# A decoder layer on one core: VectorE takes mLSTM's scaling and residual, with filled matmul columns and thinner loads

## The chip, the cores and the metric

One core of a Trainium2 chip runs the whole program; the other cores are idle. The metric is the device time of one execution in microseconds (us), as the median of several. Engines are named TensorE (PE in the profile, PEld for its weight loads), VectorE (DVE), ScalarE (ACT), GpSimd (POOL) and SyncE (SP). SyncE computes nothing here; it issues most of the transfers. The granted clock is the share of 2.4 GHz at which TensorE was let run: 1.00 or 0.50 (1.2 GHz).

## What is computed

The input is `x`, 8 sequences of 256 tokens of 256 numbers, in fp32 throughout. Three residual steps follow each other:

```python
x = x + attn(layernorm(x))                       # linear attention with gates, 16 heads of 16
x = x + mlstm(layernorm(x), ctx, ctx, ..., hops) # 8 heads of 32
x = x + moe(x)                                   # 8 experts, each token goes to its best 2
```

The change lies in the last two. The mLSTM's tail and the router's head, cut to what matters:

```python
log_D = tril(lfm) + ig                           # decay between two tokens, masked
D = exp(log_D - max(log_D))                      # the running maximum comes from a scan
C = (q @ k.T / sqrt(32) + k_hop) * D             # k_hop: q against a gathered position table
h = (C / (max(|sum(C)|, exp(-max)) + 1e-6)) @ v
hn = (h - mean(h)) / sqrt(var(h) + 1e-5)         # per head
x = x + hn * (1 + ln_w) + ln_b
logits = layernorm(x) * rn_g @ router_w.T + ...  # 8 experts, the best 2, softmax of the two
out = x + sum over the two of weight * (gelu(ln_e(x) @ w1[e] + b1[e]) @ w2[e] + b2[e])
```

## The kernel before, in words

The program is a row of stages, each a block with one instruction stream per engine. Semaphores order the streams, and every engine runs its own stream strictly in the written order. SP's queue too: a wait of SP holds up every transfer written behind it.

- **Attention** (to about 207 us) and the **hop stage** (to about 430 us). The second gathers rows of the position table, turns them on TensorE (L911, 128 columns) and multiplies them with the queries (L939, mostly 128 columns). A side chain of VectorE computes the running maximum `r_M` of the log decay for 64 rows (head and sequence) of 256 tokens and copies its second half behind it, so that 384 columns go to `run_max` in DRAM.
- **mLSTM** (about 430 to 536 us). A unit `u` is four heads of one sequence `b = u // 2`; there are 16 units and 8 sequences. Per unit: SP broadcasts the maxima of four heads to all partitions in `Dm` (L1115, one of four buffers, 4 x 384 columns), GpSimd masks two 128-column parts of it (`mask`, L1150), ScalarE makes exponentials (`decay`, L1302 and L1303), TensorE the scores into PSUM (L1208, L1211), VectorE adds the hop products from PSUM and SBUF (`add`, L1372 and L1375) and weighs the sum by `Dm` (`weigh`, L1381), TensorE multiplies with the values (L1226, L1228). Every second unit ScalarE copies a finished sequence out of PSUM (`evict`, L1311) and squares it, VectorE computes the norm (`spread`, L1387 to L1393), ScalarE the inverse deviation, VectorE multiplies it in (`scale`, L1400), and GpSimd (`residual`) multiplies by `1 + ln_w` (L1157) and adds the result to the tokens `X` (L1160), each 128x512. On VectorE the order in an even unit is add, weigh, spread and in an odd one add, weigh, scale. `router_weights` (L1438, L1439) stands behind unit 0. SP's stream loads two of the experts' `w2` (1 MB each) behind the `run_max` loads 2 and 3, the `w1` of one expert (two halves of 512 KB) with every second unit from 4 on, and the rest behind the last unit.
- **Tail and logits** (to about 566 us). For each sequence VectorE takes row moments (L1413, L1420), ScalarE the inverse deviation, VectorE the hidden rows (`hidden_rows`, L1426); TensorE turns them (L1238), ScalarE copies, TensorE multiplies with the router's 8 columns (`logits`, L1249) and VectorE adds the bias (L1432). Hidden rows go to DRAM.
- **Routing** (to about 603 us). VectorE picks the two best experts (L1692 to L1703); TensorE counts (L1595, L1596); VectorE works out a slot for each of the 4096 token and expert pairs, and which tile of 128 slots it is in (`load`, L1728, 32 x 39 columns). GpSimd multiplies that by the token number (L1558), VectorE by the pair's weight (L1744), `one_hot` (L1738) makes the place within the tile in four groups, and 32 matmuls of 2 x 39 columns (L1603) sum both into a table of token and weight per slot. Meanwhile SP loads the remaining five `w2`, `b2` broadcast to all partitions, and stores `X` to `out`.
- **Tiles** (to the end). 39 tiles of 128 slots: GpSimd fetches token rows (L1562), TensorE turns them (L1611) and multiplies twice (L1622, L1631), ScalarE applies gelu (L1674), VectorE the biases and weights, GpSimd adds the result to `out` in DRAM (L1582).

The functions that the change touches:

## Time and profile before

| | us |
|---|---|
| median of 3 runs | 905.29 (904.6 to 907.27) |
| the profiled execution | 907.76 |
| its span, first to last instruction | 905.9 |
| TensorE busy | 760.0 (84%) |
| VectorE busy | 413.6 (46%) |
| ScalarE busy | 349.3 (39%) |
| GpSimd busy | 446.1 (49%) |

The mean granted clock of TensorE is 0.905. A share of the span is a mean over stages with quite different limits, so the stretches count, not the sum. An engine's busy time holds no waits; what ended an idle stretch stands in brackets behind the instruction that followed it. On TensorE an fp32 product of two 128-partition operands shows as two records, a transpose as one.

### The profile page before, as it was taken

The numbers are of one execution on the slowest core, as the hardware profiler recorded it, in microseconds if no ns is written. First come the engines' busy times: TensorE is split into PE (matmuls) and PEld (weight loads), VectorE is DVE, ScalarE is ACT, GpSimd is POOL, SyncE is SP. The second block draws the span as 40 slices with busy tenths as digits, with TensorE's granted clock in tenths as the row PEclk, the third lists the DMA queues.
The fourth block names the chain that finished last, engine by engine and source line by source line (L and its number), as shares of the span: only waits on it lengthen the run. The fifth ranks groups of instructions, "written<-read, shape, count | busy, mean of one in ns | idle before, by whom it ended". The sixth has DMA issues, their size and how long they took to land. (4 is left out here: it accounts for less than half of the span.)

```text
span 905.9 us, 17229 instructions
## 1 busy us (share of the span) xinstructions
PE 760.0 (84%) x5884; PEld 697.5 (77%) x5885; DVE 413.6 (46%) x962; ACT 349.3 (39%) x874; POOL 446.1 (49%) x513
## 2 busy tenths in 40 slices
PE   4888888863999999777678768279999999999993
PEld 2677777643999999776668768279999999999992
DVE  2456656543455444211458885813333333333330
ACT  1333333215255444221466743005444444444430
POOL 5556555521777777775246631113444444444442
PEclk9999999985899999878689995559999999999998
DMA  8233333310333633332898952931222222222221
GB/s 277 71 96 99 101 93 111 90 34 18 98 100 100 183 104 100 105 103 78 266 252 236 263 153 99 283 115 24 36 39 35 35 39 36 35 35 35 41 30 18
DMA packets 75286, 92.01 MB, mean 102 GB/s; under 512 B 11936, under 2 KB 65504, under 8 KB 75104
## 3 DMA queue, kind: packets, MB, share of 16 engines
q0 software_dynamic: 19824, 43.93, 20.2%
q1 hardware_dynamic: 54048, 46.05, 17.2%
q10 hardware_dynamic: 1360, 1.31, 0.4%
q8 instruction: 34, 0.56, 0.2%
q14 instruction: 20, 0.16, 0.1%
HBM read 79.76 MB, written 11.50 MB: 101 GB/s over the span
## 5 line engine op out<-in xcount | busy, mean ns | idle before, releaser
L282 POOL DMA_INDIRECT G<-in_rpe,hopi x239 | 233.8, 978 | 129.5 <-issue 48.0
L1622 PEld LDWEIGHTS ps<-G,QT 128*128 128x128 f32 x1248 | 148.0, 195 | 1.9
L1622 PE MATMUL ps<-G,QT 128*128 128x128 f32 x1248 | 148.1, 278 | 0.0
L1674 ACT ACTIVATE G<-ps,U 128x128 f32<-128x128 f32 x312 | 84.9, 383 | 164.0 <-PE ps L1622 164.0
L1631 PE MATMUL ps<-G 128*128 x624 | 141.8, 380 | 1.2 <-DVE G L1806 1.2
L1631 PEld LDWEIGHTS ps<-G 128*128 128x128 f32 x624 | 115.5, 190 | 16.1 <-issue 1.6
L939 PE MATMUL ps<-U,PET 128*128 128x128 f32 (+3 forms) x768 | 105.6, 284 | 1.2 <-DVE U L1016 1.2
L911 PE MATMUL ps<-cst,G 128*128 128x128 f32 x478 | 79.1, 291 | 26.9 <-DMA G<-in_rpe,hopi 16.5
L939 PEld LDWEIGHTS ps<-U,PET 128*128 128x128 f32 x768 | 99.4, 202 | 1.5 <-ACT PET L969 1.4
L818 DVE COPY PET<-ps 128x512 f32<-128x512 f32 x64 | 44.0, 691 | 121.9 <-PE ps L911 121.9
L911 PEld LDWEIGHTS ps<-cst,G 128*128 128x128 f32 x478 | 60.4, 155 | 30.1 <-DMA G<-in_rpe,hopi 19.2
L969 ACT ACTIVATE PET<-ps 128x512 f32<-128x512 f32 (+1 forms) x65 | 38.2, 592 | 117.1 <-PE ps L911 116.7
L1582 POOL DMA_INDIRECT out<-G,slots x39 | 67.4, 1728 | 22.3 <-issue 22.3
L1562 POOL DMA_INDIRECT G<-hidden_rows,slots x39 | 39.7, 1019 | 39.9 <-DVE U L1759 19.5
L1226 PE MATMUL ps<-PET,G 128*128 128x99 f32 x256 | 44.7, 302 | 15.4 <-ACT G L1311 12.0
L1659 ACT ACTIVATE QT<-U 128x1024 f32 x39 | 43.1, 1107 | 28.4 <-DVE U L1759 28.4
L1777 DVE TENSOR_SCALAR G<-ps,U 128x128 f32<-128x128 f32 x78 | 28.4, 406 | 53.0 <-PE ps L1611 53.0
L1226 PEld LDWEIGHTS ps<-PET,G 128*128 128x128 f32 x256 | 39.1, 219 | 16.9 <-issue 10.4
L1587 POOL TENSOR_TENSOR U<-cst 128x1 f32<-128x1 f32 x39 | 7.4, 189 | 90.5 <-DMA out<-G,slots 90.5
L1150 POOL TENSOR_SCALAR_AFFINE_SELECT G<-G 128x512 f32<-128x512 f32 x32 | 27.1, 868 | 49.0 <-DMA G<-run_max 49.0
L681 DVE TENSOR_TENSOR U<-ps,cst 128x1024 f32<-128x1024 f32 x32 | 38.3, 1219 | 19.3 <-PE ps L445 18.9
L1765 DVE TENSOR_SCALAR QT<-U 128x1024 f32 x39 | 27.3, 701 | 32.1 <-issue 26.8
(231 smaller groups left out, 1211.8 us busy)
## 6 DMA issues: line engine op xcount, KB each, us to landing
G<-run_max SPq DMA_DIRECT2D x16, 768.0 KB, 7.8
G<-in_w SPq DMA_DIRECT2D x8, 1024.0 KB, 11.2
U<-in_w SPq DMA_DIRECT2D x16, 512.0 KB, 8.1
G<-in_rpe,hopi POOLq DMA_INDIRECT x239, 2.8
U<-in_ctx SPq DMA_DIRECT2D x8, 256.0 KB, 3.1
hidden_rows<-QT SPq DMA_DIRECT2D x8, 256.0 KB, 2.1
out<-X SPq DMA_DIRECT2D x1, 2048.0 KB
tokens_kept<-X SPq DMA_DIRECT2D x7, 256.0 KB, 2.1
```

Source lines behind the costliest of these rows:

```text
L282: pool.indirect_dma_start(out=dst, out_offset=None, in_=rpe_d, in_offset=bass.IndirectOffsetOnAxis(ap=hopi[:, n:n + 1], axis=0)) \
L681: nc.vector.tensor_tensor(am[c][:, j], s, tri.unsqueeze(1).unsqueeze(1).to_broadcast([P, 4, 2, P]), ALU.mult).then_inc(am_r, 1)
L818: copy(PET[:, q % NPT, 0:w], bank(turn_bank(q), 512)[:, 0:w]).then_inc(pet_r[q % 2], 1)
L911: mm = pe.transpose(o[:, n % 2, j, :], src[:, j * P:(j + 1) * P], ident)
L939: mm = pe.matmul(o, pet[:, n % 2, j, :], rhs, start=True, stop=True, skip_group_check=True)
L1226: pe.matmul(o, Dm[u % ND][:, hh, c * P:(c + 1) * P], v[0], start=True, stop=(c == 0), skip_group_check=True)
L1562: pool.indirect_dma_start(out=z_in[u], out_offset=None, in_=z_dram, in_offset=bass.IndirectOffsetOnAxis(ap=tokg[:, u:u + 1], axis=0)) \
L1582: pool.indirect_dma_start(out=out_d, out_offset=bass.IndirectOffsetOnAxis(ap=tok[:, u:u + 1], axis=0), in_=ysb[u], in_offset=None, bounds_ ...
L1622: mm = pe.matmul(bank(1 + 2 * u + c // 4, 4, P)[:, c % 4], w1c[u][:, k, c], hT[u][:, k, :], start=(k == 0), stop=(k == KC - 1))
L1631: mm = pe.matmul(bank(7, 2, D)[:, u], gel[u][:, c, :], w2s[:, one(e), c, :].rearrange("p o n -> p (o n)"), start=(c == 0), stop=(c == NI - 1))
L1659: nc.scalar.activation(w1c[u][:, 1], w1_of(e, 1), ACT.Copy) \
L1674: ins = nc.scalar.activation(gel[u][:, c, :], bank(1 + 2 * u + c // 4, 4, P)[:, c % 4], ACT.Gelu, bias=b1c[u][:, c:c + 1])
```

## The change

1. `run_max` in DRAM and each load of it shrink from 384 to 256 columns a head. The copy on VectorE goes; GpSimd's first mask now reads the columns 128 to 255 of `Dm` and writes 256 to 383, its second works in place on the first 128.
2. The `w2` loads of experts 0 to 2 stand behind the last `run_max` load. The two halves of an expert's `w1` go with two successive units.
3. GpSimd's `residual` goes. VectorE does both of its operations right behind `scale`, each waiting for the one before. `scale` no longer waits for the tokens of two sequences earlier.
4. `router_weights` moves from behind unit 0 to behind unit 6.
5. The logits multiply by the router's 8 columns repeated 16 times (128 columns); the bias is added to the first copy.
6. In the routing a third plane of `load` holds the mark itself. VectorE makes both products, before the first one-hot; the pair weights are computed earlier, ahead of the wait for the counts; the sums have 3 x 39 columns. The constants for token and padding numbers follow.
7. TensorE gets filler products of 512 columns into a PSUM bank that nobody reads: 8 ahead of the routing sums, 4 behind them.
8. `b2` lies where the third plane was and is loaded once the sums are done; it has a semaphore of its own, for which VectorE waits ahead of the tiles.

```diff
-        m_dram = nc.dram_tensor("run_max", [R, S + P], F32).ap()
+        m_dram = nc.dram_tensor("run_max", [R, S], F32).ap()
...
-                        nc.vector.tensor_copy(r_M[:, S:S + P], r_M[:, P:S]).then_inc(r_M_r, 1)
-                        nc.vector.tensor_tensor(r_ml, r_F, r_M[:, 0:S], ALU.add)
+                        nc.vector.tensor_tensor(r_ml, r_F, r_M, ALU.add)
...
-                    sp.dma_start(Dm[u % ND], m.rearrange("o h s -> (o h) s").partition_broadcast(P)).then_inc(nm_ld[u % ND], 16)
+                    sp.dma_start(Dm[u % ND][:, :, 0:S], m.rearrange("o h s -> (o h) s").partition_broadcast(P)).then_inc(nm_ld[u % ND], 16)
...
-                    if u in (2, 3):
-                        load_w2(sp, u - 2)
-                    elif u % 2 == 0:
-                        sp.wait_ge(add_r, u - 2)
-                        load_w1(sp, u // 2 - 2)
-                load_w2(sp, 2)
+                    if u >= 4:
+                        e = u // 2 - 2
+                        sp.wait_ge(add_r, 2 * e + 2)
+                        load_w1(sp, e, u % 2)
+                for e in range(NEARLY):
+                    load_w2(sp, e)
...
-                    for base, step, d in ((0, -1, Dm[u % ND][:, :, 0:P]), (1 - P, 1, Dm[u % ND][:, :, S:S + P])):
-                        ins = nc.gpsimd.affine_select(d, d, pattern=[[0, XC], [1, P]], compare_op=ALU.is_ge, fill=never,
+                    d = Dm[u % ND]
+                    for base, step, dst, src in ((1 - P, 1, d[:, :, S:S + P], d[:, :, P:S]), (0, -1, d[:, :, 0:P], d[:, :, 0:P])):
+                        ins = nc.gpsimd.affine_select(dst, src, pattern=[[0, XC], [1, P]], compare_op=ALU.is_ge, fill=never,
...
-                def residual(b):
-                    pool.wait_ge(hn_r, b + 1)
-                    h = hn[b % 2].rearrange("p c h d -> p c (h d)")
-                    nc.gpsimd.tensor_tensor(h, h, lnwb.unsqueeze(1).to_broadcast([P, 2, D]), ALU.mult).then_inc(w_r, 1)
-                    pool.wait_ge(w_r, b + 1)
-                    xt = X[:, 2 * b:2 * b + 2, :]
-                    nc.gpsimd.tensor_tensor(xt, xt, h, ALU.add).then_inc(x2_r, 1)
...
-                            mm = pe.matmul(bank(7 - b % 2, 2, E)[:, c], zs[b % NZ][:, k, c * P:(c + 1) * P], rwp[:, k, :],
+                            mm = pe.matmul(bank(7 - b % 2, 2, NRP, E)[:, c], zs[b % NZ][:, k, c * P:(c + 1) * P],
+                                           rwp[:, k, :].unsqueeze(1).to_broadcast([P, NRP, E]),
...
-                    if b >= 2:
-                        dve.wait_ge(x2_r, b - 1)
+                    if b == 0:
+                        dve.wait_ge(w_one, 1)
...
+                    dve.wait_ge(hn_r, b + 1)
+                    nc.vector.tensor_tensor(h, h, lnwb.unsqueeze(1).to_broadcast([P, 2, D]), ALU.mult).then_inc(w_r, 1)
+                    dve.wait_ge(w_r, b + 1)
+                    nc.vector.tensor_tensor(xt, xt, h, ALU.add).then_inc(x2_r, 1)
...
-                    if u == 0:
+                    if u == 6:
                         router_weights()
...
+                sp.wait_ge(filled_full, 1)
+                sp.dma_start(b2bc.rearrange("p e d -> p (e d)"), b2_d.rearrange("e d -> (e d)").partition_broadcast(P)) \
+                    .then_inc(b2_ld, 16)
...
-                pool.wait_ge(in_tile, 1)
-                nc.gpsimd.tensor_tensor(load[:, 0], load[:, 1], tok_id.unsqueeze(2).to_broadcast([P, 2 * T, NT]), ALU.mult) \
-                    .then_inc(ids_r, 1)
...
+                def keep_going(n):
+                    for _ in range(n):
+                        pe.matmul(bank(3, 512), ident, X[:, 0:2, :].rearrange("p t d -> p (t d)"), start=True, stop=True)
...
-                pe.wait_ge(ids_r, 1)
+                keep_going(8)
                 pe.wait_ge(wts_r, 1)
                 for k in range(2 * T):
                     if k % NPOS == 0:
                         pe.wait_ge(pos_r, k // NPOS + 1)
-                    mm = pe.matmul(bank(2, 2, NT), posh[:, k, :], load[:, :, k, :], start=(k == 0), stop=(k == 2 * T - 1))
+                    mm = pe.matmul(bank(2, NPL, NT), posh[:, k, :], load[:, :, k, :], start=(k == 0), stop=(k == 2 * T - 1))
                 mm.then_inc(filled_full, 1)
+                keep_going(4)
...
-                one_hot(0)
-                one_hot(1)
-                dve.wait_ge(ids_r, 1)
-                nc.vector.tensor_tensor(load[:, 1], load[:, 1], pair_w.unsqueeze(2).to_broadcast([P, 2 * T, NT]), ALU.mult) \
+                dve.wait_ge(in_tile, 1)
+                nc.vector.tensor_tensor(load[:, 1], load[:, 0], tok_id.unsqueeze(2).to_broadcast([P, 2 * T, NT]), ALU.mult)
+                nc.vector.tensor_tensor(load[:, 2], load[:, 0], pair_w.unsqueeze(2).to_broadcast([P, 2 * T, NT]), ALU.mult) \
                     .then_inc(wts_r, 1)
-                one_hot(2)
-                one_hot(3)
+                for g in range(2 * T // NPOS):
+                    one_hot(g)
...
                 fetch_index(2, 0)
+                dve.wait_ge(b2_ld, 16)
```

## Rows read from the trace of the kernel before

**Rows 1.** Windows: stretch, length, busy of PE, PEld, DVE, ACT, POOL; clock, DMA share, GB/s.

```profile
482.00:532.00 50.00, 39.51 (x413) 36.80 (x412) 44.35 (x55) 36.03 (x96) 30.12 (x25) 1.00 0.94 258
566.00:605.00 39.00, 15.91 (x71) 15.09 (x72) 22.70 (x54) 3.50 (x4) 4.29 (x3) 0.50 0.72 228
605.00:905.90 300.90, 286.17 (x1948) 268.98 (x1948) 99.58 (x304) 120.06 (x349) 126.13 (x190) 0.98 0.21 33
```

**Rows 2.** Costliest groups: busy us, mean ns, idle before them, what ended it.

```profile
L1150 POOL TENSOR_SCALAR_AFFINE_SELECT G<-G 128x512 f32<-128x512 f32 x32 | 27.1, 868 | 49.0 <-DMA G<-run_max 49.0
```

**Rows 3.** Timeline of VectorE in the mLSTM: start, length, instruction, idle before it.

```profile
459.23 0.18 DVE L1387 SCALAR_TENSOR_TENSOR G<-G 128x16 f32<-128x16 f32 x1 [4.99 <-ACT G L1311]
461.40 1.22 DVE L1372 TENSOR_TENSOR G<-ps,U 128x1024 f32<-128x1024 f32 x1
...
531.64 1.22 DVE L1372 TENSOR_TENSOR G<-ps,U 128x1024 f32<-128x1024 f32 x1
```

**Rows 4.** VectorE's groups by line, 461.4 to 531.64 us, columns as in rows 2.

```profile
L1381 DVE TENSOR_TENSOR G<-G 128x1536 f32<-128x1536 f32 x12 | 22.2, 1850 | 0.4
...
L1400 DVE TENSOR_TENSOR G<-G 128x512 f32<-128x512 f32 x6 | 5.4, 902 | 0.0
...
L1389 DVE SCALAR_TENSOR_TENSOR G<-G 128x16 f32<-128x16 f32 x6 | 2.5, 420 | 0.2
...
L1387 DVE SCALAR_TENSOR_TENSOR G<-G 128x16 f32<-128x16 f32 x6 | 1.8, 299 | 9.1 <-ACT G L1311 9.1
```

**Rows 5.** Single lines: shortest, median and longest in ns, first and last start.

```profile
L1381 DVE TENSOR_TENSOR G<-G x16: 1757/1759/2366, 441.5 to 533.5; 128x1536 f32<-128x1536 f32 x16
L1400 DVE TENSOR_TENSOR G<-G x8: 655/685/1120, 464.9 to 542.9; 128x512 f32<-128x512 f32 x8
L1150 POOL TENSOR_SCALAR_AFFINE_SELECT G<-G x32: 627/637/2155, 437.3 to 525.1; 128x512 f32<-128x512 f32 x32
L1372 DVE TENSOR_TENSOR G<-ps,U x16: 1210/1218/1224, 438.1 to 531.6; 128x1024 f32<-128x1024 f32 x16
```

**Rows 6.** VectorE's groups by line, 430 to 461.4 us: the router's weights.

```profile
L1438 DVE TENSOR_SCALAR GT<-cst,PET 128x128 f32<-128x128 f32 x2 | 0.5, 273 | 0.0
```

**Rows 7.** Timeline of VectorE in the tail and the logits.

```profile
544.32 2.06 DVE L1426 TENSOR_SCALAR QT<-X,U 128x256 f32<-128x256 f32 x2
...
547.14 0.71 DVE L1426 TENSOR_SCALAR QT<-X,U 128x256 f32<-128x256 f32 x2
...
565.52 0.17 DVE L1432 TENSOR_TENSOR U<-ps,PET 128x16 f32<-128x16 f32 x1 [1.53 <-PE ps L1249]
```

**Rows 8.** Windows: two blocks of logits, and the hop stage's start.

```profile
548.91:553.82 4.91, 4.91 (x26) 4.91 (x26) 3.30 (x18) 2.19 (x6) 0.00 (x0) 0.50 0.31 101
...
230.00:232.00 2.00, 2.00 (x12) 2.00 (x11) 1.03 (x4) 0.43 (x1) 1.63 (x2) 0.50 0.41 90
232.00:234.00 2.00, 2.00 (x20) 2.00 (x19) 0.69 (x1) 0.39 (x1) 1.39 (x3) 1.00 0.54 156
```

**Rows 9.** Timeline of the routing and the first tiles.

```profile
570.78 0.64 PE L1596 MATMUL ps<-PET,cst 128*128 128x128 f32 x2
...
576.71 1.46 DVE L1728 TENSOR_TENSOR G<-cst,PET 128x1248 f32<-128x1248 f32 x1
...
580.60 2.36 DVE L1738 TENSOR_TENSOR QT<-cst,PET 128x1024 f32<-128x1024 f32 x2
...
584.43 13.91 PE L1603 MATMUL ps<-G,QT 128*128 128x78 f32 x64 [13.02 <-DVE G L1744]
...
603.03 0.66 PE L1611 MATMUL ps<-cst,G 128*128 128x128 f32 x2 [4.69 <-issue]
...
605.34 9.96 PE L1622 MATMUL ps<-G,QT 128*128 128x128 f32 x64
...
618.81 3.73 PE L1622 MATMUL ps<-G,QT 128*128 128x128 f32 x32
```

**Rows 10.** DMA issues: count, KB each, median us from issue to landing.

```profile
G<-in_b SPq DMA_DIRECT2D x1, 1024.0 KB, 4.9
```

More of the change, by code:

```diff
@@ L786, in build @@
         r_t, r_l, r_F, r_a = [E1[0:R, k * S:(k + 1) * S] for k in range(4)]
-        r_ml, r_M = U[0:R, KH_W:KH_W + S], U[0:R, KH_W + S:KH_W + 2 * S + P]
-        r_rev, r_one = U[0:R, KH_W + 2 * S + P:KH_W + 2 * S + 2 * P], ones[0:R, 0:1].to_broadcast([R, S])
-        m_dram = nc.dram_tensor("run_max", [R, S + P], F32).ap()
+        r_ml, r_M = U[0:R, KH_W:KH_W + S], U[0:R, KH_W + S:KH_W + 2 * S]
+        r_rev, r_one = U[0:R, KH_W + 2 * S:KH_W + 2 * S + P], ones[0:R, 0:1].to_broadcast([R, S])
+        m_dram = nc.dram_tensor("run_max", [R, S], F32).ap()
         q_v, q_a, side_cp = sem("q_v"), sem("q_a"), sem("side_cp")
@@ L879, in _ @@
             def _(sp):
-                sp.wait_ge(r_M_r, 2)
+                sp.wait_ge(r_M_r, 1)
                 sp.dma_start(m_dram, r_M).then_inc(r_dma, 16)
@@ L1092, in build, with load_w1 @@
         w2s = KH[:, 0:E * (I // P) * D].rearrange("p (e n d) -> p e n d", e=E, n=I // P)
-        def load_w1(sp, e):
-            for k in range(KC):
-                sp.dma_start(w1s[:, k, :, e], w1_d[e, k * P:(k + 1) * P].rearrange("p (c n) -> p c n", n=P)).then_inc(f_wt, 16)
+        def load_w1(sp, e, k):
+            sp.dma_start(w1s[:, k, :, e], w1_d[e, k * P:(k + 1) * P].rearrange("p (c n) -> p c n", n=P)).then_inc(f_wt, 16)
         def load_w2(sp, e):
@@ L1127, in _ @@
                         context(u // 2 + 1)
-                    if u in (2, 3):
-                        load_w2(sp, u - 2)
-                    elif u % 2 == 0:
-                        sp.wait_ge(add_r, u - 2)
-                        load_w1(sp, u // 2 - 2)
-                load_w2(sp, 2)
+                    if u >= 4:
[4 more added lines that the diff above has]
+                    load_w2(sp, e)
                 for e in range(NUNIT // 2 - 2, E):
                     sp.wait_ge(add_r, 2 * e + 2)
-                    load_w1(sp, e)
+                    for k in range(KC):
+                        load_w1(sp, e, k)
                 sp.wait_ge(m_ld, 16 * 5)
@@ L1172, in _ @@
                     mask(u)
-                    if u >= 5 and u % 2 == 1:
-                        residual((u - 5) // 2)
-                residual(B - 2)
-                residual(B - 1)
             @block.tensor
@@ L1493, in build @@
         f_ch, f_df, f_ex, f_pk, f_ps = sem("f_ch"), sem("f_df"), sem("f_ex"), sem("f_pk"), sem("f_ps")
-        in_tile, ids_r, wts_r, pos_r, filled_full, tok_r = (
-            sem("in_tile"), sem("ids_r"), sem("wts_r"), sem("pos_r"), sem("filled_full"), sem("tok_r"))
-        f_st = sem("f_st")
+        in_tile, wts_r, pos_r, filled_full, tok_r = (
+            sem("in_tile"), sem("wts_r"), sem("pos_r"), sem("filled_full"), sem("tok_r"))
+        f_st, b2_ld = sem("f_st"), sem("b2_ld")
         NI = I // P
@@ L1503, in build @@
         ysb = [cg(D) for _ in range(2)]
-        shared = RING[:, 0:cg.at]
         b2bc = cg(E, D)
-        load = shared[:, 0:2 * 2 * T * NT].rearrange("p (a k n) -> p a k n", a=2, n=NT)
+        NPL = 3
+        load = RING[:, 0:NPL * 2 * T * NT].rearrange("p (a k n) -> p a k n", a=NPL, n=NT)
         w1c = [QT[:, u].rearrange("p b s -> p (b s)").rearrange("p (k c n) -> p k c n", k=KC, n=P) for u in range(2)]
@@ L1634, in down @@
                     mm.then_inc(Y_full, 1)
-                pe.wait_ge(f_wt, 16 * (4 + 3 * E))
+                pe.wait_ge(f_wt, 16 * (3 + 3 * E))
                 turn_z(0, 0, 0)
@@ L1662, in _ @@
                 act.preload_act_table(ACT.Gelu)
-                act.wait_ge(f_wt, 16 * (4 + 3 * E))
+                act.wait_ge(f_wt, 16 * (3 + 3 * E))
                 act.wait_ge(tok_r, 1)
@@ L1703, in _ @@
                 nc.vector.tensor_tensor(M2, M2, M1, ALU.subtract).then_inc(f_df, 1)
+                dve.wait_ge(f_ex, 1)
+                link(nc.vector.tensor_scalar(PR, M2, 1.0, None, ALU.add))
+                link(nc.vector.reciprocal(pair_w[:, 0:T], PR))
+                link(nc.vector.tensor_tensor(pair_w[:, T:2 * T], M2, pair_w[:, 0:T], ALU.mult))
                 dve.wait_ge(f_ps, 1)
@@ L1727, in _ @@
                 link(nc.vector.tensor_tensor(first_of, slot_f, pos, ALU.subtract))
-                nc.vector.tensor_tensor(load[:, 1], first_slot.unsqueeze(1).to_broadcast([P, 2 * T, NT]),
+                nc.vector.tensor_tensor(load[:, 0], first_slot.unsqueeze(1).to_broadcast([P, 2 * T, NT]),
                                         first_of.unsqueeze(2).to_broadcast([P, 2 * T, NT]), ALU.is_equal).then_inc(in_tile, 1)
-                dve.wait_ge(f_ex, 1)
-                link(nc.vector.tensor_scalar(PR, M2, 1.0, None, ALU.add))
-                link(nc.vector.reciprocal(pair_w[:, 0:T], PR))
-                link(nc.vector.tensor_tensor(pair_w[:, T:2 * T], M2, pair_w[:, 0:T], ALU.mult))
                 dve.wait_ge(z_st, 16 * (B + 1))
```

26 lines of the change are left out of this document (13 added, 13 removed).

## The prediction

> **What bounds the kernel now.** I read the busy time by stretch first. In the expert tiles after 605 us TensorE is busy 286.17 of 300.90 us at a granted clock of 0.98 [rows 1]: nothing in the change touches a tile, so that third of the span moves in time and keeps its length. Between 566 and 605 us, the routing, the same engine works at clock 0.50, its lower level of 1.2 GHz, and waits more than it works. In the mLSTM stretch 482 to 532 VectorE is busy 44.35 of 50 us and the DMA engines 0.94. The costliest groups say what the mLSTM waits for: GpSimd's masks stood idle for 49.0 us until a load of `run_max` had landed [rows 2]. The mask holds up ScalarE's exponentials, ScalarE works in order, so its copy of finished values comes late, and VectorE's spread of block 0 stood 4.99 us behind that copy [rows 3]. Counted from VectorE's fourth addition (461.40) to the sixteenth (531.64), 70.24 us are six pairs of units [rows 3]; its lines in that stretch split them. 9.1 us are idle, again behind ScalarE's copy. Operations that run long cost 5.9 us: twelve weighings at 1.850 against 1.757, six scalings at 0.902 against 0.685, and the three small operations at the head of the spread at some 0.42, 0.42 and 0.30 against 0.18 [rows 4, 5]. That leaves (70.24 - 9.1 - 5.9) / 6 = 9.21 us a pair in which VectorE truly works.
>
> **The change part by part**, against the profiled execution's 907.76 us (span 905.9 and 1.9 around it; the median of the runs shown is 905.29).
>
> *Start of the mLSTM: -5.0.* A `run_max` load shrinks from 768 KB to 512 KB (256 of 384 columns for four heads), the mask makes the third part from the second, and the two 1 MB loads of expert weights that stood between the first `run_max` loads go behind the stage. The masks then come in time, so does the copy, and the 4.99 us of idle go [rows 3]. Next late is the values product of the unit itself. Bounds: 0, if the products at the low clock and not the loads set this start; 6.5, if other short waits go too.
>
> *Units 3 to 15: +0.1.* VectorE takes over two operations a block, ln_w times the normed values and the addition to the tokens, both of 128x512 with both operands in SBUF. The scaling has that form and takes 0.685 [rows 5]: 9.21 + 2 x 0.685 = 10.58 a pair, 63.5 for six. The router's four small products move in here from the first unit, two of 0.273 and two no longer [rows 6]: 0.9. The idle 9.1 goes, as loads are a third thinner and ScalarE's copy, no longer behind a late mask, is ready before a pair that is this long. The long operations I keep at 5.9: GpSimd's own products, which stretched VectorE, go, but three operations a block now meet the masks where one did. Sum 70.3 against 70.24. Bounds: -5.8 with nothing stretched; four masks of 0.637 a pair blocking VectorE outright are 15.3 instead of 5.9, +9.5; or the idle stays, +9.2. I stay near today's rows because masks remain the cause of the small ones.
>
> The rows show VectorE's addition that reads PSUM between 1.210 and 1.224 us, never stretched, while weighing and scaling, from SBUF twice, reach 2.366 and 1.120 and a mask 2.155 [rows 5]. The Trainium skill ("SBUF — State Buffer", section "Who interferes with whom") says that a VectorE instruction with two SBUF inputs and a GpSimd instruction that reads SBUF exclude each other, the loser waiting for the whole instruction. The rows agree; by the rule alone every one of the added operations that meets a mask waits it out, which is the upper bound of +9.5, where today's rows give +0.1.
>
> *Tail and logits: -2.0.* From 531.64 to the last bias addition at 565.69 [rows 3, 7] there are 34.05 us. Two blocks' new operations fall here, four times 0.685: +2.7. The pair of hidden-row operations that took 2.06 beside GpSimd's product falls back to 0.71 [rows 7]: -1.35. Then TensorE, wholly busy at clock 0.50, sets 4.91 / 2 = 2.45 us a block, against VectorE's 3.30 / 2 = 1.65 [rows 8]. The logits get 128 columns instead of 8. The hop stage has the same mix, 128-column transposes and products, and its clock went from 0.50 to 1.00 after some microseconds of it [rows 8]; I take it that it does so here after two blocks. A filled record costs at the low clock twice 3.73 / 32, so 0.233 [rows 9], against the mean of 4.91 / 26 = 0.189 here: at most +0.35 for a block of eight. Two blocks +0.7, five at VectorE's pace 5 x -0.8: -3.3. Bounds: +4.2 if the clock stays (2.7 - 1.35 + 8 x 0.35), -4.6 if the new operations hide behind TensorE.
>
> *Routing: -8.6.* The pair weights move into VectorE's wait for TensorE's counts: nothing. GpSimd's product of the token numbers becomes a second 1.46 us operation on VectorE, and all four one-hots (1.18 each) stand behind the products, so TensorE's sums start at 576.71 + 3 x 1.46 + 1.18 = 582.27 instead of 584.43 [rows 9]. Before, 64 records took 13.91, at 1.2 GHz. Now eight filler products of 512 columns, 16 records of 4 x 0.1166 = 0.47 us at 2.4 GHz, run from 571.42, when the counts end [rows 9]: 7.5 us, and 2.5 more for a start at the low clock, as the first expert products show (64 records in 9.96, where 7.46 would do [rows 9]): done at 581.4, just before the sums can start. These then run at the high clock, 64 x 0.1166 = 7.5, to 589.73 instead of 598.34. The other one-hots take 1.18 per 16 records and stay ahead. Bounds: -8.6; and if the clock stays low the fillers last 14.9, to 586.3, and the sums 13.91, to 600.2: +1.9.
>
> *Into the tiles: -1.0.* Four more fillers (8 x 0.47 = 3.7) lie in the 4.69 us in which TensorE waits for the first token rows [rows 9]; the first products then find the high clock, -2.5. But the 1 MB of b2 (4.9 us to landing [rows 10]) is now issued as the sums end, and moves beside the fetch of those rows, which today has the queues to itself. Bounds: -2.5 and +4.9; I take -1.0. VectorE's wait for b2 stands behind its first weights and hidden rows, later than the landing. `out` stores and the five remaining weight loads keep their order.
>
> Sum: -5.0 + 0.1 - 2.0 - 8.6 - 1.0 = -16.5, so 891.3 for the profiled execution and 888.8 for the median.
>
> **The rivals.** (B) *VectorE is the bound.* The engine that gets work is the busiest of the stretch, 89% [rows 1]. If the masks block it outright (+9.4 over my sum) or the idle before the spread stays (+9.1), the time is 898. For it: 5.9 us of stretching already. Against: GpSimd's sixteen products leave, and beside one of them VectorE's pair took 2.06 instead of 0.71 [rows 7]. The Trainium skill ("Perfetto Trace Analysis", section "Optimizing Scalar/DVE Operations") advises the opposite move, work off a saturated VectorE, though it adds that between these two engines it may not help; by it the mLSTM would lose the 8.2 us of the twelve added operations, 897.0, about this rival's time.
>
> (C) *The fillers stand in the way.* If TensorE stays at 1.2 GHz through logits and routing, every filled column and filler is queued ahead of awaited work at the low price: logits +4.2, sums +1.9, the last four fillers 8 x 0.93 - 4.69 = +2.8; with -5.0 and +0.1 from the mLSTM that is +4.0, 909.3, slower. It decides on whether the clock rises before the sums start; the sums alone swing by 10.5. For it: the clock was 0.50 in 548.91 to 553.82, with TensorE wholly busy, and from 566 to 605 [rows 1, 8]. Against: what it did there were 8-column and 78-column products; with the hop stage's 128 columns it rose.
>
> (D) *All of it comes in.* No stretching (-5.8 instead of +0.1), new operations hidden in the tail (-4.6), the start of the tiles whole (-2.5): -26.5, 878.8. For it: no GpSimd operation but the masks is left.
>
> (E) *The start is not the loads'.* If the low clock of the first units sets it, -5.0 goes: 893.8.
>
> **How the numbers follow.** Forecast 888.8 (880 to 895) 0.64, B 0.12, C 0.06, D 0.10, E 0.08. The range 879 to 898 takes in E, most of D and B and leaves out C. What a measurement can tell from no change is 0.3%, 2.7 us: faster is all but C and the far ends of B, 0.92; C's upper part is slower, 0.05; 0.03 between.
>
> **What would show it.** Right: the idle before the first spread gone; pairs of units at 11 to 12 us as now, with VectorE above 0.95; a clock of 1.00 by the third block of logits and all through the routing sums, which last 7.5 us; the first expert products in 7.5. Wrong: pairs over 12.5 us; a spread that still waits for ScalarE's copy; a clock of 0.50 while the fillers run, or fillers that end after 582; the first token rows over 6 us behind the end of the sums.

## The result, and the profile after

The changed kernel takes 915.23 us (median of ten, 912.97 to 917.35), the kernel before beside it 907.25 (904.08 to 911.1). The ratio is 1.0089, 95% interval 1.0068 to 1.0111: 0.9% slower. The prediction was 888.8 with a range of 879 to 898, so both sign and range missed. The profiled execution takes 917.25 us against 907.76. Cut at the events that the prediction used:

| stretch | before | after | measured | predicted |
|---|---|---|---|---|
| to the first add of the mLSTM | 438.13 | 440.24 | +2.1 | 0 |
| first to fourth add | 23.27 | 24.14 | +0.9 | -5.0 |
| fourth to sixteenth add | 70.24 | 80.11 | +9.9 | +0.1 |
| sixteenth add to last bias | 33.9 | 27.7 | -6.2 | -2.0 |
| last bias to end of the sums | 32.8 | 24.0 | -8.8 | -8.6 |
| end of the sums to first hidden product | 7.0 | 9.8 | +2.8 | +1.5 |
| tiles, to the end | 300.6 | 309.4 | +8.9 | -2.5 |

(The prediction's -1.0 for the way into the tiles is split here: -2.5 for first products at the high clock, which lie in the last line, and the rest above it.) Two lines carry the loss. The windows of the page after, columns as in [rows 1], show both:

```profile
482.00:532.00 50.00, 38.70 (x335) 35.62 (x335) 42.16 (x58) 32.22 (x88) 11.46 (x14) 0.86 0.68 170
566.00:605.00 39.00, 26.65 (x147) 18.68 (x146) 24.93 (x70) 6.52 (x11) 2.17 (x2) 0.95 0.82 258
605.97:915.40 309.43, 289.68 (x1947) 268.81 (x1946) 95.21 (x304) 120.06 (x349) 134.22 (x190) 0.97 0.21 32
```

VectorE got more work in the mLSTM and is less busy there, 42.16 instead of 44.35 of 50 us [rows 1]. The tiles have the same instructions as before and last 8.9 us longer; GpSimd is busy 134.22 instead of 126.13 us in them.

**The loads.** The masks' row of the costliest groups, answering [rows 2], and the rows of the DMA queues and of the load:

```profile
L1150 POOL TENSOR_SCALAR_AFFINE_SELECT G<-G 128x512 f32<-128x512 f32 x32 | 25.3, 815 | 80.7 <-DMA G<-run_max 80.7
...
q1 hardware_dynamic: 54048, 41.82, 17.3%
...
G<-run_max SPq DMA_DIRECT2D x16, 512.0 KB, 10.7
```

The same three of the kernel before ([rows 2] has the first):

```profile
q1 hardware_dynamic: 54048, 46.05, 17.2%
...
G<-run_max SPq DMA_DIRECT2D x16, 768.0 KB, 7.8
```

A load of two thirds of the bytes lands in 10.7 us instead of 7.8. The queue moves 4.2 MB less in as many packets, and its packets take no less time in all: on that account a piece of 1 KB costs as much as one of 1.5 KB did. Where such loads run alone, 441 to 444 us of the changed kernel, 87 GB/s move at a DMA share of 0.85 (the last two columns):

```profile
441.00:444.00 3.00, 1.10 (x6) 0.81 (x4) 1.06 (x2) 0.00 (x0) 0.37 (x1) 0.50 0.85 87
```

In the kernel before, 434 to 437 us, its loads of 1.5 KB pieces run alone:

```profile
434.00:437.00 3.00, 1.79 (x12) 1.31 (x16) 0.00 (x0) 0.60 (x1) 0.00 (x0) 0.50 0.73 244
```

The wait reaches VectorE by the prediction's chain, mask, exponentials, ScalarE in order, only further on. From the fourth to the sixteenth add its groups and their idle time, answering [rows 3, 4]:

```profile
L1370 DVE TENSOR_TENSOR G<-G 128x1536 f32<-128x1536 f32 x12 | 21.6, 1803 | 0.4
...
L1393 DVE TENSOR_TENSOR G<-G,PET 128x512 f32<-128x512 f32 x6 | 5.1, 847 | 0.2
L1390 DVE TENSOR_TENSOR G<-G 128x512 f32<-128x512 f32 x6 | 4.9, 823 | 10.9 <-ACT G L1310 10.9
L1395 DVE TENSOR_TENSOR X<-X,G 128x512 f32<-128x512 f32 x6 | 4.8, 795 | 0.2
```

The 9.1 us of idle ahead of the spread are gone, and 10.9 us stand ahead of the scaling, behind ScalarE's inverse deviation.

**The tiles.** Every second tile loses half a microsecond. GpSimd, VectorE and TensorE around one such tile, changed kernel (out<-G is the scatter into `out`, L1579 the mark that it has arrived, G<-hidden_rows the fetch, L1762 VectorE's copy of weights, L1608 the turning of fetched rows, L1628 the second of a tile's two expert products, the down product):

```profile
749.41 0.69 DVE L1762 TENSOR_SCALAR QT<-U 128x1024 f32 x1 [0.88 <-issue]
749.46 2.11 POOL L1574 DMA_INDIRECT out<-G,slots  x1 [0.65 <-issue]
753.80 0.20 POOL L1579 TENSOR_TENSOR U<-cst 128x1 f32<-128x1 f32 x1 [2.23 <-DMA out<-G,slots]
754.92 1.02 POOL L1554 DMA_INDIRECT G<-hidden_rows,slots  x1 [0.48 <-issue]
758.09 0.38 PE L1608 MATMUL ps<-cst,G 128*128 128x128 f32 x2
758.66 3.71 PE L1628 MATMUL ps<-G 128*128 x16 [0.19 <-issue]
764.40 2.10 POOL L1574 DMA_INDIRECT out<-G,slots  x1 [0.65 <-issue]
```

and the kernel before:

```profile
751.45 0.69 DVE L1765 TENSOR_SCALAR QT<-U 128x1024 f32 x1 [0.58 <-issue]
751.72 1.89 POOL L1582 DMA_INDIRECT out<-G,slots  x1 [0.57 <-issue]
...
753.39 3.62 PE L1631 MATMUL ps<-G 128*128 x16
...
758.96 1.59 POOL L1582 DMA_INDIRECT out<-G,slots  x1 [0.57 <-issue]
758.98 0.71 DVE L1765 TENSOR_SCALAR QT<-U 128x1024 f32 x1 [0.87 <-issue]
762.93 0.18 POOL L1587 TENSOR_TENSOR U<-cst 128x1 f32<-128x1 f32 x1 [2.38 <-DMA out<-G,slots]
763.92 1.02 POOL L1562 DMA_INDIRECT G<-hidden_rows,slots  x1 [0.48 <-issue]
767.68 0.38 PE L1611 MATMUL ps<-cst,G 128*128 128x128 f32 x2
767.90 3.62 PE L1631 MATMUL ps<-G 128*128 x16
```

Before, the scatter of every second tile (758.96) starts 0.02 us ahead of VectorE's copy and takes 1.59 us. After, GpSimd needs 0.65 instead of 0.57 us to start it, the copy is first by 0.05 us, and the scatter takes 2.11. At the tiles in between the copy was first before the change too, by 0.27 us at 751.72, and there the scatter took 1.89. Behind it hangs a ring: scatter to mark 4.34 us, mark to fetch 1.12, fetch to the down product 3.74, down product to the next such scatter 5.74, together 14.94 us for two tiles. With the rows of before it is 3.97 + 0.99, the 3.74 of after, and 5.57 from the down product at 753.39 to the first of these scatters: 14.27. TensorE's own work for two tiles is 14.5 (the down products of the kernel before follow each other every 7.26 us). So the ring was just hidden, and is now just not: the down product starts 0.57 us behind the turning instead of 0.22.

The gains came in. The first of these rows ends the logits, the others are the sums and the way into the tiles ([rows 7, 9] before):

```profile
572.19 0.17 DVE L1426 TENSOR_TENSOR U<-ps,PET 128x16 f32<-128x16 f32 x1 [0.78 <-PE ps L1237]
...
588.81 7.37 PE L1599 MATMUL ps<-G,QT 128*128 128x117 f32 x64 [2.68 <-DVE QT L1736]
...
603.92 0.41 PE L1608 MATMUL ps<-cst,G 128*128 128x128 f32 x2 [4.29 <-issue]
...
605.97 9.90 PE L1619 MATMUL ps<-G,QT 128*128 128x128 f32 x64
```

### The profile page after: what moved, and what is told of

Read it like the earlier page. It is cut to its first block and busy times, and to the rows that moved or that the text cites. A ratio compares the mean times of both kernels' runs of the same rounds, so it can differ in the third digit from the quotient of the medians.

```text
span 915.4 us, 17273 instructions
## 1 busy us (share of the span) xinstructions
PE 768.1 (84%) x5908; PEld 693.0 (76%) x5909; DVE 415.2 (45%) x978; ACT 348.5 (38%) x874; POOL 423.0 (46%) x496
## 3 DMA queue, kind: packets, MB, share of 16 engines
q1 hardware_dynamic: 54048, 41.82, 17.3%
## 5 line engine op out<-in xcount | busy, mean ns | idle before, releaser
L1628 PE MATMUL ps<-G 128*128 x624 | 143.0, 382 | 6.3 <-issue 5.1
L1628 PEld LDWEIGHTS ps<-G 128*128 128x128 f32 x624 | 115.4, 190 | 24.8 <-issue 10.6
L939 PE MATMUL ps<-U,PET 128*128 128x128 f32 (+3 forms) x768 | 103.3, 279 | 1.2 <-DVE U L1016 1.2
L911 PE MATMUL ps<-cst,G 128*128 128x128 f32 x478 | 78.1, 289 | 27.3 <-DMA G<-in_rpe,hopi 16.9
L939 PEld LDWEIGHTS ps<-U,PET 128*128 128x128 f32 x768 | 97.1, 199 | 1.5 <-ACT PET L969 1.4
L1574 POOL DMA_INDIRECT out<-G,slots x39 | 75.3, 1931 | 21.4 <-issue 21.4
L1214 PE MATMUL ps<-PET,G 128*128 128x99 f32 x256 | 47.8, 318 | 7.0 <-ACT G L1300 4.2
L1579 POOL TENSOR_TENSOR U<-cst 128x1 f32<-128x1 f32 x39 | 7.4, 189 | 90.4 <-DMA out<-G,slots 90.4
L1214 PEld LDWEIGHTS ps<-PET,G 128*128 128x128 f32 x256 | 41.7, 232 | 8.9 <-DVE G L1370 4.8
L1291 ACT ACTIVATE G<-G,AT 128x256 f32<-128x256 f32 x64 | 31.7, 496 | 36.5 <-POOL G L1150 36.5
## 6 DMA issues: line engine op xcount, KB each, us to landing
G<-run_max SPq DMA_DIRECT2D x16, 512.0 KB, 10.7
U<-in_w SPq DMA_DIRECT2D x16, 512.0 KB, 10.9
```

The source lines that it names most:

```text
L911: mm = pe.transpose(o[:, n % 2, j, :], src[:, j * P:(j + 1) * P], ident)
L939: mm = pe.matmul(o, pet[:, n % 2, j, :], rhs, start=True, stop=True, skip_group_check=True)
L1214: pe.matmul(o, Dm[u % ND][:, hh, c * P:(c + 1) * P], v[0], start=True, stop=(c == 0), skip_group_check=True)
L1574: pool.indirect_dma_start(out=out_d, out_offset=bass.IndirectOffsetOnAxis(ap=tok[:, u:u + 1], axis=0), in_=ysb[u], in_offset=None, bounds_ ...
L1628: mm = pe.matmul(bank(7, 2, D)[:, u], gel[u][:, c, :], w2s[:, one(e), c, :].rearrange("p o n -> p (o n)"), start=(c == 0), stop=(c == NI - 1))
```

## The experiments

All runs in one table, with the stretches of their profiled execution in us (starts of records, but for the end of the sums). The ratio is to the kernel before on the same chip.

| kernel | us | ratio, 95% | load lands | 4th to 16th add | 16th add to last bias | sums' end to product | tiles |
|---|---|---|---|---|---|---|---|
| before | 907.25 | | 7.8 | 70.2 | 33.9 | 7.0 | 300.6 |
| after | 915.23 | 1.0089 (1.0068-1.0111) | 10.7 | 80.1 | 27.7 | 9.8 | 309.4 |
| e1_pitch | 900.05 | 0.9920 (0.9895-0.9946) | 6.4 | 71.6 | 29.1 | 9.5 | 309.1 |
| e2_full | 902.82 | 0.9957 (0.9931-0.9982) | 7.2 | 71.6 | 27.7 | 7.3 | 309.5 |
| e5_shift48_before | 906.53 | 0.9996 (0.9968-1.0024) | 7.0 | 69.2 | 34.8 | 7.3 | 299.3 |
| e6_shift208_after | 923.92 | 1.0177 (1.0127-1.0226) | 10.2 | 79.5 | 26.6 | 10.4 | 307.4 |
| f1_pool17 | 892.96 | 0.9859 (0.9812-0.9906) | 6.3 | 69.4 | 27.7 | 9.2 | 298.9 |
| f2_spacer | 896.09 | 0.9893 (0.9847-0.9939) | 6.4 | 69.8 | 27.5 | 9.0 | 301.2 |
| f3_residual_pool | 890.08 | 0.9827 (0.9781-0.9874) | 6.4 | 68.4 | 27.7 | 9.6 | 299.0 |
| f4_b2_late | 896.64 | 0.9888 (0.9840-0.9935) | 6.5 | 70.9 | 27.7 | 6.5 | 306.4 |
| g1_best | 887.37 | 0.9792 (0.9769-0.9816) | 6.6 | 68.4 | 28.8 | 6.9 | 299.1 |
| g2_no_fillers | 893.45 | 0.9855 (0.9831-0.9879) | 6.5 | 71.5 | 29.2 | 7.7 | 300.1 |
| g3_narrow_logits | 897.49 | 0.9898 (0.9873-0.9922) | 6.6 | 71.4 | 34.9 | 9.9 | 299.4 |
| g4_rows_together | 884.26 | 0.9741 (0.9711-0.9772) | 4.6 | 65.1 | 27.7 | 8.8 | 300.2 |
| h1_together_b2 | 879.41 | 0.9707 (0.9683-0.9731) | 4.8 | 65.7 | 27.7 | 6.6 | 299.5 |
| h2_together_b2_pool | 881.56 | 0.9725 (0.9701-0.9748) | 4.5 | 66.9 | 26.0 | 6.6 | 298.5 |
| h3_before_together | 899.91 | 0.9930 (0.9908-0.9953) | 5.8 | 66.3 | 33.1 | 7.1 | 300.0 |

### Why thinner loads land later

```diff
-        m_dram = nc.dram_tensor("run_max", [R, S], F32).ap()
+        m_dram = nc.dram_tensor("run_max", [R, S + P], F32).ap()[:, 0:S]
```

> The changed kernel, with rows of run_max 384 columns (1.5 KB) apart in DRAM again; still only 256 columns (1 KB) of each are written and loaded. Theory A (the address): four rows that lie 8 KB apart are read slowly, rows 12 KB apart are not. Then a load lands in under 8 us instead of 10.7, the stretch from the 4th to the 16th add falls from 80.1 to about 72 us, and the time from 915 to about 907 us. Theory B (the piece): pieces of 1 KB into rows of 1.5 KB are slow as such. Then landing stays at 10.7, the stretch at 80, the time at 915 us.

```profile
G<-run_max SPq DMA_DIRECT2D x16, 512.0 KB, 6.4
```

A load lands in 6.4 us, the stretch takes 71.6, the time falls by 15 us to 900.05. That is twice what was expected, as the start gains too: first to fourth add 17.6 us instead of 24.1. The pieces are the same 1 KB, only the address has changed: theory A. Undoing the thinning alone says that the loads are nearly the whole loss of that stretch:

```diff
...
-                    sp.dma_start(Dm[u % ND][:, :, 0:S], m.rearrange("o h s -> (o h) s").partition_broadcast(P)).then_inc(nm_ld[u % ND], 16)
+                    sp.dma_start(Dm[u % ND], m.rearrange("o h s -> (o h) s").partition_broadcast(P)).then_inc(nm_ld[u % ND], 16)
...
```

> The changed kernel with the thinning alone undone: run_max has 384 columns again, VectorE copies the second half behind the first, and a load brings 4 x 384 columns; the order of the loads, VectorE's new work and all else stay. If the thin loads are the whole loss of units 3 to 15, whatever the reason (theories A and B alike), a load lands in about 8 us, the 4th to the 16th add takes 70 to 74 us instead of 80.1 and the time is about 907 us. Theory C (VectorE's two new operations of a sequence, and not the loads, stretch it): the stretch stays at 78 us or more, the time at 913 or more.

71.6 us too, against 70.2 in the kernel before, and theory C falls. So 256 columns at the old distance are worth no more in this stretch than 384. Which addresses are slow is told by a third layout:

```diff
...
-                sp.dma_start(m_dram, r_M).then_inc(r_dma, 16)
+                for h in range(HX):
+                    sp.dma_start(m_dram.rearrange("(b h) s -> h b s", h=HX)[h], r_M[h * B:(h + 1) * B]).then_inc(r_dma, 16)
...
-                    m = m_dram.rearrange("(h b) s -> b h s", b=B)[b:b + 1, j * XC:(j + 1) * XC]
+                    m = m_dram.rearrange("(b h) s -> b h s", b=B)[b:b + 1, j * XC:(j + 1) * XC]
```

> The changed kernel with GpSimd's loop in its old place, and the rows of run_max 1 KB apart as in the changed kernel, but in another order: the four rows of a load lie next to each other, 4 KB in one piece, instead of 8 KB apart. Theory A1 (the distance of 8 KB between the four rows is what reads slowly): a load lands in 6 to 7 us and the total is about 893 us. Theory A2 (128 partitions that read the same few KB are slow whenever these lie on few addresses, and together more so): 10 us or more to land, and 905 us or more.

```profile
q1 hardware_dynamic: 54096, 41.82, 15.6%
...
G<-run_max SPq DMA_DIRECT2D x16, 512.0 KB, 4.6
```

Theory A1, and better than it said. With the same bytes and 48 packets more (the eight stores), the packets take 15.6 instead of 17.3% of the span, a load lands in 4.6 us, and against f1_pool17 (below), from which it differs in the layout of `run_max` alone, the median is 8.7 us lower; the stretch from the 4th to the 16th add shows 4.3 us of it. The Trainium skill ("DMA: Bandwidth & Descriptors", section "Latency and other measured facts") tells of rows in DRAM whose distance is a large power of two, 2 to 8 MiB, that are copied at down to half the rate, and advises padding the rows by some KiB or laying tiles out in one piece. These runs show a loss of that kind at a distance of 8 KB between four rows that 128 partitions read: 512 bytes of padding a row gave 6.4 instead of 10.7 us, one piece 4.6. Whether the reason is the same, and which part of the memory stands in the way, no run here shows.

### Why the tiles got longer

```diff
+                for _ in range(96):
+                    pe.wait_ge(r_full, 1)
                 keys(0)
```

(Two waits make one instruction.)

> The kernel before, with 48 more instructions on TensorE that do nothing (waits for a semaphore that was reached long ago), where TensorE idles at the start of mLSTM: as many as the 12 fillers of the changed kernel add ahead of the tile loop. Theory P (placement): where the loop's instructions lie in TensorE's program decides; from the first product of 512 hidden columns in the tiles to the end the time goes from 300.6 to about 309.5 us, with a gap of 0.3 to 0.4 us ahead of every second down product, and the total from 907 to about 916 us. Theory Q (the state in which the loop is entered, its late first fetch): nothing changes there, 300.6 us and 907 us.

Nothing moves: 299.3 us. The place of TensorE's loop in its program isn't it, and the reverse agrees:

```diff
+                    if q == 0:
+                        for _ in range(256):
+                            pe.wait_ge(r_full, 1)
...
+                for _ in range(160):
+                    pe.wait_ge(r_full, 1)
                 keys(0)
```

> The changed kernel with 208 more do-nothing instructions on TensorE, in two places where it idles (hop stage and start of mLSTM), so that its tile loop lies 256 instructions later than in the kernel before. Theory P (placement, in pages of 256 instructions): the tiles take 300.5 us again instead of 309.4, the gap ahead of every second down product is gone, and the total is about 906 us. Theory Q (the entry): 309.4 and 915 us stay.

The gap stays, 307.4 us. (The waits cost more than thought: the first add comes 15.6 us later, at 455.84 instead of 440.24 us, which is more than the whole rise of the total to 923.92.) Theory P falls. Theory Q, the entry, is still open; GpSimd's rows with 0.65 instead of 0.57 us suggest another: the place of its loop. The change took 17 instructions out of GpSimd's program ahead of it, the 16 products of `residual` and that of the token numbers. On e1_pitch, 34 waits (17 instructions) put back while GpSimd idles:

```diff
+                for _ in range(34):
+                    pool.wait_ge(z_st, 16 * (B + 1))
                 pool.wait_ge(z_st, 16 * (B + 1))
                 pool.wait_ge(tok_r, 1)
```

> The changed kernel with rows of run_max 1.5 KB apart, and 17 more do-nothing instructions (34 waits for semaphores long reached) on GpSimd where it idles ahead of its first fetch: the change took 17 instructions out of GpSimd's program ahead of the tile loop, so the loop lies again where it lay before. Theory G (placement of GpSimd's loop): the 0.65 us that GpSimd needs between its wait and the scatter in every second tile become 0.57 again, the scatter starts ahead of VectorE's copy of weights and takes 1.59 instead of 2.10 us, the tiles take 300.5 instead of 309.1 us and the total is about 891 us. Theory Q (the way the loop is entered): 309 and 900 us stay.

```profile
755.89 1.59 POOL L1576 DMA_INDIRECT out<-G,slots  x1 [0.57 <-issue]
...
755.91 0.70 DVE L1764 TENSOR_SCALAR QT<-U 128x1024 f32 x1 [0.87 <-issue]
```

0.57, 1.59, and 298.9 us: theory G. The entry is unchanged, so theory Q falls. Is it the race with the copy? On e1_pitch, GpSimd's loop left where it is:

```diff
+                    nc.vector.memset(pad_v[:, u:u + 1], 0.0)
                     nc.vector.tensor_scalar(w1c[u][:, 0], w1_of(e, 0), 1.0, None,
```

> The changed kernel with rows of run_max 1.5 KB apart, and one tiny memset on VectorE ahead of each copy of 128x1024 weights in the tile loop, so that this copy starts about 0.1 us later. Theory R (a race: where the copy starts ahead of the scatter, GpSimd's scatter takes 2.10 instead of 1.59 us, and that half microsecond closes a ring scatter - put - fetch - turn - down - addition that is then longer than TensorE's work for two tiles): every second scatter takes 1.59 us again, the tiles 300 to 302 us, the total 891 to 893 us. If the scatter is slow for another reason, or its half microsecond doesn't decide: 309 us or some us more, total 900 or more.

```profile
744.90 0.77 DVE L1763 TENSOR_SCALAR QT<-U 128x1024 f32 x1
...
744.94 1.59 POOL L1574 DMA_INDIRECT out<-G,slots  x1 [0.65 <-issue]
```

GpSimd still needs 0.65 us, yet the scatter takes 1.59 and the tiles 301.2. So it is the half microsecond that decides, and the race that makes it: theory R. The copy's start still reads 0.04 us ahead of the scatter's, but now the copy is the longer one, 0.77 instead of 0.69 us, as if it had waited. The Trainium skill ("SBUF — State Buffer", section "Who interferes with whom") says that a copy or scaling of VectorE can take the port pair that it shares with GpSimd, and that whoever issues first keeps it for the whole instruction; 1.59 against 2.11 us with the order turned agrees, and so do the 1.89 us where the copy had a lead of 0.27 and less of it was left. In all seventeen profiles the 0.65 us stand where GpSimd's loop lies 17 instructions earlier than before, and 0.57 where it lies as before or one instruction off. Why the place costs 0.08 us isn't shown.

### The way into the tiles

On e1_pitch:

```diff
                 sp.wait_ge(filled_full, 1)
+                sp.wait_ge(Z_full, done(1))
                 sp.dma_start(b2bc.rearrange("p e d -> p (e d)"), b2_d.rearrange("e d -> (e d)").partition_broadcast(P)) \
```

> The changed kernel with rows of run_max 1.5 KB apart, where the load of b2 waits until the first two tiles' rows have been turned. Theory D (the 1 MB of b2 stands in the way of the first fetch): the fetch lands in about 3 us instead of 5.1, the end of the sums to the first hidden product takes 7.3 instead of 9.5 us, the total falls by about 2 us, to 898. Theory S (the 2 MB store of the tokens is what is still in flight): 9 to 9.5 us and 900 us stay. In the tiles nothing should change (309 us), unless the entry decides (theory Q): then 300.

```profile
586.81 0.41 PE L1609 MATMUL ps<-cst,G 128*128 128x128 f32 x2 [1.19 <-issue]
...
588.65 7.37 PE L1620 MATMUL ps<-G,QT 128*128 128x128 f32 x64
```

Theory D: 6.5 instead of 9.5 us, though the total, 896.64 against 900.05, can't be told from e1_pitch's by the intervals. TensorE idles 1.19 instead of 4.29 us behind its last filler, and the first 64 records take 7.37 instead of the 9.90 of the changed kernel: the clock, which had fallen over the long wait, stays at 1.00. That part isn't sure: g1_best and h1_together_b2, with the same late load, have 8.50 and 8.66, and f1_pool17 without it 8.45. Nor is b2 alone in the way. In e2_full and g2_no_fillers it stands in its old place and the stretch takes 7.3 and 7.7 us; there the last store to `out` lands 0.7 and 0.0 us behind the issue of the first fetch, in e1_pitch 2.3. So by these runs it is b2 together with the stores that costs this much, and theory S has a part in it.

### Who should scale, and what the columns do

f3 undoes VectorE's part on e1_pitch, with the old `residual` on GpSimd:

```diff
...
                 for u in range(3, NUNIT):
                     mask(u)
+                    if u >= 5 and u % 2 == 1:
+                        residual((u - 5) // 2)
+                residual(B - 2)
+                residual(B - 1)
...
```

> The changed kernel with rows of run_max 1.5 KB apart, and the scaling by ln_w and the addition to the tokens back on GpSimd as in the kernel before. Theory V (VectorE bounds units 3 to 15 once the loads are fast: 11.9 us a pair with no idle time): the 4th to the 16th add falls from 71.6 to 63 to 67 us, and the tail grows by the 2 us that the last residual took on GpSimd; the total falls by 3 to 6 us. Theory L (what VectorE saves it loses again to GpSimd at work beside it): 70 to 72 us, and the total is 1 to 3 us longer. On the tiles: GpSimd's loop lies one instruction ahead of where it lay in the kernel before; theory G (placement) then has them at about 300.5 us, theory Q (entry) at 309.

68.4 us: between the theories, and the tail did not grow. The tiles are those of theory G, 299.0, with GpSimd's loop one instruction off its old place. Against f1_pool17, which has the same tiles, 890.08 and 892.96 overlap in their intervals. With the rows together the question is put again. h1 is g4 with the diff of f4, and h2 is h1 with that of f3 in place of the 34 waits:

> The changed kernel with the four rows of a load next to each other in run_max, the late load of b2 and GpSimd's loop in its old place; VectorE keeps the scaling by ln_w and the addition. The parts found so far should add up: 884 us less the 3 us of the late b2, about 881 us, with about 65 us from the 4th to the 16th add, 6.5 us from the end of the sums to the first hidden product, 299 to 300 us in the tiles.

> The kernel of the run before it (rows next to each other, late b2), with the scaling by ln_w and the addition to the tokens on GpSimd as in the kernel before the change. Theory V (VectorE is the bound of units 3 to 15 once the loads are fast): the 4th to the 16th add takes 58 to 62 us instead of 65, the total is 3 to 6 us shorter, 875 to 878. Theory L (GpSimd's operations cost VectorE as much as they save it, or ScalarE and GpSimd become the bound): 64 to 66 us and 880 to 882 us.

879.41 and 881.56, intervals overlapping, and 66.9 us, just over what theory L said: theory L. The stretch's groups on VectorE say why. h1, VectorE does it:

```profile
L1371 DVE TENSOR_TENSOR G<-G 128x1536 f32<-128x1536 f32 x12 | 21.3, 1776 | 0.4
...
L1394 DVE TENSOR_TENSOR G<-G,PET 128x512 f32<-128x512 f32 x6 | 4.5, 743 | 0.2
L1396 DVE TENSOR_TENSOR X<-X,G 128x512 f32<-128x512 f32 x6 | 4.1, 692 | 0.2
```

h2, GpSimd does it:

```profile
L1383 DVE TENSOR_TENSOR G<-G 128x1536 f32<-128x1536 f32 x12 | 25.1, 2096 | 0.4
...
L1390 DVE SCALAR_TENSOR_TENSOR G<-G,EX 128x16 f32<-128x16 f32 x6 | 2.6, 431 | 0.2
L1389 DVE SCALAR_TENSOR_TENSOR G<-G 128x16 f32<-128x16 f32 x6 | 2.5, 410 | 2.2 <-ACT G L1313 2.2
```

VectorE saves the 8.6 us of its two operations and pays 3.8 in weighings, some 3 in the small operations of the spread and 2.2 of idle. The kernel before, with the diff of g4, gains as well:

> The kernel before, with its rows of 384 columns in another order: the four rows of a load lie next to each other, 6 KB in one piece, instead of 12 KB apart. If the reading of run_max held up units 3 to 15 of the kernel before (the prediction had it hold up only the first three): a load lands in 5 to 6 us instead of 7.8, the 4th to the 16th add takes 62 to 66 us instead of 70.2, the total is 895 to 900 us. If not: only the first units gain, 68 to 70 us and 902 to 905 us.

66.3 us and 0.7% faster: reading `run_max` had held up all the units, not the first three alone. (Its rows fill `Dm` without a gap, and its queue shows 47952 packets instead of 54048, so here the pieces grew as well.)

On f1_pool17, the two means for the clock:

```diff
-        NZ, NRP = 4, 16
+        NZ, NRP = 4, 1
```

> The changed kernel with rows of run_max 1.5 KB apart and GpSimd's loop in its old place (893 us), where the logits multiply 8 columns again instead of 128. Theory K (filled columns bring TensorE's clock back, and that is where the tail gained 6 instead of 2 us): from the 16th add to the last bias 27.7 becomes 30 to 33 us, the total 896 to 898 us. Theory M (the tail is shorter because the last residual no longer stands between VectorE and GpSimd, and narrower products are cheaper if anything): 27 to 28 us, and 892 to 893 us.

```diff
-                keep_going(8)
...
-                keep_going(4)
```

> The changed kernel with rows of run_max 1.5 KB apart and GpSimd's loop in its old place (893 us), without the 12 filler products on TensorE. The prediction's step: without them the 64 records of the sums run at 1.2 GHz again and take about 14 instead of 7.4 us, and the first hidden products stay at 1.2 GHz; total 900 to 902 us. Rival: the logits' filled columns alone keep the clock up into the sums; then the sums stay below 9 us and the total rises by 0 to 2 us.

With 8 columns the stretch to the last bias is 34.9 us, longer than theory K said, and the granted clock 0.50 from 534 us on to its end; with 128 it is 1.00 by the end. (The totals, 897.49 and 892.96, have intervals that just overlap.)

```profile
552.00:556.00 4.00, 3.98 (x36) 3.78 (x34) 1.17 (x5) 1.30 (x3) 0.00 (x0) 1.00 0.61 202
```

(f1_pool17, its last 4 us of logits; g3's last 5.4 us are the next row.)

```profile
560.00:565.40 5.40, 5.15 (x25) 5.05 (x25) 0.52 (x3) 0.71 (x2) 0.00 (x0) 0.50 0.22 73
```

The fillers are another matter. The first of these rows shows the sums of g2_no_fillers, the second those of h1_together_b2, which has the fillers:

```profile
574.47 9.85 PE L1600 MATMUL ps<-G,QT 128*128 128x117 f32 x64 [11.03 <-DVE QT L1736]
```

```profile
562.65 9.00 PE L1603 MATMUL ps<-G,QT 128*128 128x117 f32 x64 [3.01 <-DVE QT L1740]
```

Without fillers the sums take 9.85 instead of 7.37 us, not 14, and the total, 893.45, can't be told from 892.96. The rival came nearer: not that the clock was still up (it read 0.64 over the 16.7 us before), but that it came up while the sums of 117 columns ran, mean 0.74, where with those of 78 columns it had stayed at 0.50 [rows 1, 9]. The clock had also been down for 12 us there and for 42 in the kernel before, so that the columns did it isn't shown. And the fillers don't always bring the whole: in five of the thirteen runs that have them (e2_full, g1_best, g4_rows_together, h1 and h2) the clock fell once more about the start of the sums, and they took 9.00 us at a mean of 0.81; in the others they took 7.4 at 1.00.

Last, the diffs of e1, f3 and f4 together:

> The changed kernel with rows of run_max 1.5 KB apart, the scaling by ln_w and the addition to the tokens back on GpSimd, and the load of b2 behind the turning of the first two tiles' rows: the three repairs that the runs so far point to. If they add up, 3 to 4 us less than the 890 us of the kernel without the late b2: about 886.5 us, with 6.5 us from the end of the sums to the first hidden product and 299 us in the tiles. If the late b2 collides with the first scatter or with the loop's weights: 890 us or more.

887.37: they add up. h1_together_b2 beats it and both kernels: 879.41 us, 2.9% below the kernel before.

## Why the prediction was wrong

- *Start, -5.0.* Measured +0.9. The failed step is that a load of two thirds of the bytes lands sooner, so that "the masks then come in time": the number of bytes was taken for the cost, and where the rows lie was not looked at. A load took 10.7 us instead of 7.8. With fast loads the step holds: the first to the fourth add takes 16.9 to 21.1 us in the changed kernel with rows 12 KB apart and 14.9 to 17.6 with rows together, against 23.27 before and the 18.3 forecast.
- *Units 3 to 15, +0.1.* Measured +9.9, for the same reason ("the idle 9.1 goes, as loads are a third thinner"). What came is the bound "or the idle stays, +9.2", with the idle ahead of the scaling. The sum of VectorE's work itself was sound: 69.4 to 71.6 us with rows 12 KB apart, 70.3 forecast. Rival B has this price under its second condition, that the idle stays, but VectorE was not the bound: it was busy 67.01 of the 80.11 us. It becomes the bound once the loads are fast (64.08 of 65.73 us busy in h1), and then costs nothing over the sum.
- *Tail and logits, -2.0.* Measured -6.2. The mechanism was the predicted one, the clock's return by the filled columns; its size was missed. From the first to the last bias the -3.3 forecast came as -5.7 (16.42 to 10.70 us): the clock rose after two blocks of logits as forecast, but these cost nothing more (2.43 against 2.45 us a block), all six others gained and not five, and they came at 1.57 down to 0.95 us, where VectorE's busy time in two early blocks, 1.65 each, had been taken as the pace. Ahead of the first bias +1.35 was forecast and -0.5 came. The columns are worth some 6 to 7 us (34.9 with 8 of them, 27.5 to 29.2 with 128).
- *Routing, -8.6.* Measured -8.8, sums of 7.37 for 7.5 forecast. So the number was right in part by luck: the fillers got 6.4 us of credit, and without them the loss is 2.5, or 0.85 against the runs whose sums took 9.00.
- *Into the tiles, -1.0.* Measured +2.8 and first products of 9.90. The failed term is the -1.0 for b2 beside the fetch: of the two bounds, -2.5 and +4.9, the one with b2 in the way was the near one. Its row [rows 10] was in hand; that the stores to `out` and b2 now end later than the sums was not worked out.
- *Tiles, 0.* Measured +8.9. "Nothing in the change touches a tile" failed: the change moved GpSimd's loop in its program, a scatter that took 1.59 us took 2.11, and the ring behind it 14.94 us. The 14.27 of 14.5 us above say how little it had to spare before.
- Rival C, the one on the slow side, named a cause that didn't occur: the clock read 1.00 from 581 us on, ahead of the sums at 588.81.
- Of the prediction's own signs of being wrong two came: pairs of units of 13.4 us, and first token rows 7.7 us behind the end of the sums.

The 2.1 us ahead of the first add are no part of it: up to there the programs differ by one small copy and by the first loads, whose masks come behind this add in the changed kernel (443.63 us), and over the runs but e6_shift208_after the first add lies between 437.4 and 441.8 us with no order by kernel.

## What to carry over

Here the cost of a small broadcast load was where its rows lie: put the rows that one load reads next to each other before making the load smaller, and read GB/s beside the DMA share. Where two engines share a resource within a tenth of a microsecond in a loop, work out the ring of waits through it and its slack; a change elsewhere in an engine's program can use it up. That a part "moves in time and keeps its length" is a claim like any other, with a price if it fails.

## What was not expected of the hardware

Four 1 KB rows read by all 128 partitions land in 10.7 us at a distance of 8 KB, 6.4 at 12 KB, 4.6 side by side. Seventeen instructions fewer ahead of GpSimd's loop lengthen the issue of every second scatter from 0.57 to 0.65 us. VectorE's copy starting 0.05 us ahead of a scatter instead of 0.02 behind lengthens the scatter from 1.59 to 2.11 us.
